# A one-row matmul for the attention's bias, and a maximum over one element for the statistics copy

### What does this kernel compute?

```python
        out = jnp.einsum('bhqk,bkhd->bqhd', attn, V).reshape(b, s, NUM_HEADS * HEAD_DIM)
        return out @ Wo + bo
```

```python
        mean = jnp.mean(x, axis=(0, 2), keepdims=True)
        var = jnp.var(x, axis=(0, 2), keepdims=True)
        xn = (x - mean) * jax.lax.rsqrt(var + BN_EPS)
        x = jax.nn.relu(gamma[None, :, None] * xn + beta[None, :, None])
        x = x.reshape(B, F, N, K)
        return jnp.max(x, axis=-1)
```

### What does the change do?

The bias is no longer added by VectorE: after each of the four products with `wvo`, a second product of a row of ones with row 0 of `bvo` is accumulated into `psM`. The copy of the statistics becomes a maximum over an axis of length one.

```diff
-        a_bias = sem("a_bias")
             def add_attention(t):
                 dve.wait_ge(a_w_ps, t + 1)
-                dve.wait_ge(a_bias, 1)
                 dve.tensor_tensor(x[:, t, :], psM[:, :], x[:, t, :], ALU.add).then_inc(x_up[2], 1)
...
-            dve.wait_ge(pre_sb, 5)
-            dve.tensor_tensor(x[:, :, :], x[:, :, :], bvo[:, :].unsqueeze(1).broadcast_to([P, NT, D]), ALU.add).then_inc(a_bias, 1)
             softmax_top(1)
...
                 dve.bn_aggr(gcur[:, slot, :], gst[:, slot, 0:len(by_vector(last)), :]).then_inc(gcur_up, 1)
                 dve.wait_ge(gcur_up, b + 1)
-                dve.tensor_copy(gagg[:, bass.ds(b, 1), :].rearrange("p a s -> p (a s)"), gcur[:, slot, :]).then_inc(gagg_up, 1)
+                dve.tensor_reduce(gagg[:, bass.ds(b, 1), :].rearrange("p a s -> p (a s)"), gcur[:, slot, :].unsqueeze(2), AX.X, ALU.max).then_inc(gagg_up, 1)
...
                 if t:
                     pe.wait_ge(a_ot_sb, t)
-                    pe.matmul(psM[:, :], uT, wvo[:, :], start=True, stop=True).then_inc(a_w_ps, 1)
+                    pe.matmul(psM[:, :], uT, wvo[:, :], start=True, stop=False)
+                    pe.matmul(psM[:, :], onesrow[:, :], bvo[0:1, :], start=False, stop=True).then_inc(a_w_ps, 1)
```

### What does the profiler show before the change?

One profiled execution on the slowest core, in us unless ns is written; L12 is line 12 of the kernel. 1 busy time (PEld: TensorE's weight loads), 2 busy tenths in 40 slices (PEclk: granted clock), 3 DMA queues, 4 the chain that ended last, 5 costly groups with the idle time before them and its releaser, 6 DMA issues.

```text
span 845.6 us, 19922 instructions
## 1 busy us (share of the span) xinstructions
PE 633.0 (75%) x7375; PEld 277.8 (33%) x7375; DVE 775.4 (92%) x1724; ACT 665.8 (79%) x774; POOL 456.5 (54%) x266
## 2 busy tenths in 40 slices
PE   1586669776868718787876877788777877999688
PEld 0222223544533303233322323333333333444243
DVE  7979999898864999999999999999999999999863
ACT  3899984423399919898998989899898996999811
POOL 3000016010369957999999899899988980000000
PEclk9976668656779968999999899999988898999979
DMA  6344452003150502240504224050522405740001
GB/s 226 103 149 158 147 167 99 3 2 125 76 205 7 207 0 108 102 200 9 208 16 192 115 95 200 8 208 2 206 101 107 205 3 215 271 199 8 26 1 50
DMA packets 20059, 95.80 MB, mean 113 GB/s; under 512 B 7573, under 2 KB 12705, under 8 KB 15882
## 3 DMA queue, kind: packets, MB, share of 16 engines
q1 hardware_dynamic: 19978, 94.59, 29.0%
HBM read 90.13 MB, written 2.88 MB: 110 GB/s over the span
## 4 chain that ended last, share of the span: by engine, by line
DVE 58%; ACT 14%; PE 13%; issue 9%; DMA 2%; DVEq 1%; SPq 1%; POOL 1%; ACTq 0%; POOLq 0%
DVE idx L670 14%; DVE val L665 13%; DVE left L667 11%; ACT hot L1093 7%; DVE xnT L848 6%; PE psG L1423 5%; DVE gagg L855 4%; ACT junk L1132 4%; PE psG L1466 4%; DVE gst L845 3%; DMA pts_dram<-hot 1%; DVE st L615 1%; SPq L348 1%; POOL hot L565 1%; PE psK L1195 1%
## 5 line engine op out<-in xcount | busy, mean ns | idle before, releaser
L1423 PE MATMUL psG<-hot,fcur 128*32 128x512 bf16 x6144 | 387.7, 406 | 119.0 <-ACT hot L1093 104.3
L565 POOL TENSOR_SCALAR hot<-spread,stepb 128x2048 uint8<-128x2048 f16 x216 | 422.9, 1985 | 45.8 <-PE psG L1423 30.6
L1093 ACT ACTIVATE hot<-spread,stepb 128x2048 uint8<-128x2048 f16 x200 | 388.5, 1999 | 0.0
L1423 PEld LDWEIGHTS psG<-hot,fcur 128*32 128x32 bf16 x6144 | 163.8, 101 | 341.3 <-ACT hot L1093 116.3
L670 DVE FIND_INDEX8 idx<-val,key 128x8 uint32<-128x512 f32 x256 | 170.3, 680 | 0.0
L665 DVE MAX8 val<-left 128x8 f32<-128x512 f32 x192 | 122.2, 676 | 0.0
L848 DVE TENSOR_REDUCE xnT<-psG 128x512 f32 (+1 forms) x128 | 86.2, 674 | 20.6 <-ACT junk L1132 20.6
L667 DVE MATCH_REPLACE8 left<-val,left 128x512 f32<-128x512 f32 x128 | 85.3, 672 | 0.0
L1195 PE MATMUL psK<-pts 4*128 4x512 f32 x128 | 70.5, 674 | 18.2 <-DMA pts<-pts_dram 18.2
L835 DVE TENSOR_SCALAR hot<-spread,pos 128x2048 bf16<-128x2048 f16 x96 | 66.2, 746 | 0.1
L526 POOL COPY spread<-wkv 128x512 f32<-128x512 f32 x1 | 0.6, 611 | 113.3 <-DMA hot<-in_L_attn_Wo 113.3
(11 more groups left out here) (256 smaller groups left out, 620.9 us busy)
## 6 DMA issues: line engine op xcount, KB each, us to landing
spread<-idx_dram SPq DMA_DIRECT2D x16, 4096.0 KB, 11.8
spread<-in_ctx SPq DMA_DIRECT2D x16, 1024.0 KB, 4.8
fcur<-feat SPq DMA_DIRECT2D x16, 96.0 KB, 12.8
x<-in_x SPq DMA_DIRECT2D x1, 1024.0 KB, 5.4
hot<-in_L_attn_Wo SPq DMA_DIRECT2D x1, 1024.0 KB
hot<-in_L_attn_mask SPq DMA_DIRECT2D x1, 1024.0 KB, 5.5
hot<-in_L_attn_weight SPq DMA_DIRECT2D x1, 1024.0 KB, 7.7
key<-max_dram SPq DMA_DIRECT2D x16, 64.0 KB, 2.0
```

What stands on the lines that cost most here:

```text
L565: pool.tensor_scalar(low_bytes(i % 2, m), spread[:, slot, RG * D * i:RG * D * (i + 1)], SAT, stepb[:, m:m + 1], ALU.mult, ALU.add).then_in ...
L1093: act.activation(low_bytes(i % 2, m), spread[:, slot, RG * D * i:RG * D * (i + 1)], ACT.Identity, bias=stepb[:, m:m + 1], scale=SAT).then_ ...
L1423: mm = pe.matmul(psG[F * j:F * j + F, i % 4, :], fcur[:, slot, part, m, :], hot[:, i % 2, m, D * j:D * j + D], start=(part == 0 and m == O ...
```

### How fast was the old version?

| | before |
|---|---|
| median of 3 runs | 856.55 us |
| lowest and highest | 843.73 and 892.54 us |
| the profiled execution, its span | 847.56 us, 845.6 us |
| VectorE busy | 775.4 us (92%) |
| ScalarE busy | 665.8 us (79%) |
| TensorE busy | 633.0 us (75%) |
| GpSimd busy | 456.5 us (54%) |
| copies into `gagg`, share of the chain that ended last | 4% |

### Faster or slower?

Run time went down by 3.0%.

The changed kernel takes 817.76 us, median of 4 runs (816.46 to 821.66). The kernel before, run beside it, takes 850.59 us (843.73 to 892.54). The ratio is 0.9695, with a 95% interval of 0.9633 to 0.9756: 3.0% faster. The ratio leaves out the two slow runs of the kernel before (856.55 and 892.54 us, over 1.5% above its fastest); the other two took 843.73 and 844.63 us. The four runs after lie within 5 us of each other.

A forecast was written before the change was run, and what follows sets the result against it. VectorE was taken to lead the attention stage's waits and limit the pair loop (busy 332.7 of 334 us). Sum: 847.6 - 21 (long stall) - 10 (short waits) = 817 us, bias zero; range 808 to 829 us.

The forecast's parts named there:

- The long wait: Statistics copy on VectorE: one run of 21.83 us waits while GpSimd writes; the maximum gives about 21 us back.
- The ten short waits of the pair loop: Statistics copies in the pair loop: ten waits cost about 14 us in all, of which 10 us are kept as gain.
- The limit: Pair loop: GpSimd, busy 317 of 334 us, and ScalarE, busy 310, become the next limit after VectorE.
- The bias, zero within 1 us: Attention stage: 2.3 us removed from VectorE, about 2.7 us added by the last two TensorE products; net zero within 1 us.
- The reading of the wait: Statistics copy: it cannot start while GpSimd is writing, and got in only when GpSimd had run out of freed buffers.

### Why was the prediction right?

The prediction was 817 us, within 808 to 829 us, and faster; measured were 817.76 us. The main cause it named is the one the chip shows: the copy of 128x2 numbers within SBUF was held while GpSimd wrote its blocks, and the maximum isn't. With only the copy replaced by the maximum, and VectorE still adding the bias, the kernel took 810.06 us against 846.85 us for the kernel before in the same rounds. With only the bias moved to TensorE, and the copy kept, it took 853.26 us; with the full change and one useless copy behind each maximum 853.32 us; with the full change but a copy whose source lies in PSUM in place of the maximum 820.86 us.

- **The long wait (21.83 us in one copy), 21 us back.** Right. The prediction reckoned that GpSimd and VectorE both need about 35.7 us for a batch. The time from the first statistics copy to the second fell from 57.28 to 35.63 us, that is 21.7 us.
- **The ten short waits of the pair loop, 14 us, of which 10 would come back.** Right. The nine batches from the second copy on fell from 333.87 to 322.61 us, 11.3 us. The limit was named too: GpSimd, busy 317 of 334 us before, is busy 322.60 of 322.60 us after. ScalarE, also named, still has about 11 us to spare.
- **The bias, zero within 1 us.** Wrong, and the largest miss. The term was 2.3 us saved on VectorE against 2.7 us added on TensorE: 1.3 to 1.4 us for each added product, only the last two of four on the path. No row gave that price; the value products in the prediction's own rows, two instructions with a median of 1059 ns, came to 2.1 us. Measured are 2.1 us for three of the four added products (twice 1056 ns or more) and 1.1 us for the first, and VectorE waited 7.0 us in three of four additions for TensorE, where it had waited 1.8 us in two. The wait went on in the next stage, outside the change, as shown below. The first statistics were 4.9 us late, 7.5 us later than with only the maximum. In medians the bias costs 7.7 us (817.76 against 810.06 us), 10.8 us between the kernel with the copy from PSUM and the one with only the maximum, and about 5 us with the copy kept, where the interval still allows no loss at all.
- **The reading of the wait.** Half right. The prediction let the copy in when GpSimd had run out of freed buffers. That holds for the long waits. The short ones ended where one operation of GpSimd ended and the next began, without a pause: a copy of 380.45 us ended at 382.27 us, the running operation at 382.25 us.
- **The close hit.** It owes something to luck. The sum began at a profiled run of 847.6 us and took off 31 us; the ratio of 0.9695 on runs of about 844 us is a gain of 26 us. Between the profiles the gather gave 32.9 us, a little more than forecast, and the bias took 4.9 us back, which the sum had at nothing. The high starting point hides most of that.

The bias's cost is seen in VectorE's additions of the attention output. The last two of the four, before and after, with the wait in front of each in brackets:

```profile
206.05 0.69 DVE L724 TENSOR_TENSOR x<-psM,x 128x512 f32<-128x512 f32 x1 [1.56 <-PE psM L1376]
...
210.69 0.69 DVE L724 TENSOR_TENSOR x<-psM,x 128x512 f32<-128x512 f32 x1 [0.21 <-PE psM L1376]
```

```profile
204.20 0.69 DVE L722 TENSOR_TENSOR x<-psM,x 128x512 f32<-128x512 f32 x1 [3.55 <-PE psM L1373]
...
211.46 0.69 DVE L722 TENSOR_TENSOR x<-psM,x 128x512 f32<-128x512 f32 x1 [2.84 <-PE psM L1373]
```

In the next stage VectorE waits for the experts' products, before and after:

```profile
217.32 0.17 DVE L780 COPY spread<-psG 128x16 f32<-128x16 f32 x1 [1.38 <-PE psG L1344]
```

```profile
221.04 0.17 DVE L776 COPY spread<-psG 128x16 f32<-128x16 f32 x1 [4.33 <-PE psG L1340]
```

With only the maximum there is no such wait. So of the 7.5 us by which the first statistics come later than there, 2.3 us are lost by the last addition of the attention (211.46 against 209.21 us), and about 4 us in this one wait.

The granted clock goes with it. The window of the attention's second half, first in the kernel with only the maximum:

```profile
188.00:211.00 23.00, 15.47 (x182) 10.13 (x181) 20.29 (x50) 7.75 (x16) 0.00 (x0) 0.73 0.32 126
```

and in the kernel after, with the first added product and the long stretch at the lower level below it:

```profile
188.00:211.00 23.00, 18.38 (x159) 8.64 (x159) 15.54 (x37) 6.26 (x14) 0.00 (x0) 0.51 0.43 183
...
185.05:186.18 1.13, 1.13 (x4) 0.37 (x4) 1.13 (x5) 0.00 (x0) 0.00 (x0) 1.00 0.00 0
188.30:225.80 37.50, 31.96 (x219) 20.89 (x219) 24.41 (x68) 11.87 (x23) 1.32 (x1) 0.50 0.27 113
```

TensorE is busy 3 us more for fewer instructions, VectorE 4.8 us less. The granted clock is 0.51 instead of 0.73: that is, nearly all at the lower level, 1.2 of 2.4 GHz; in the 16 us ahead of it the kernel after had been granted 0.79. The first added product, at a granted clock of 1.00, took 1.1 us; the other three, at 0.50, took 2.1 us each. The low level lasts on into the next stage: the products of the experts, outside the change, have a median of 421 ns after and 275 ns with only the maximum. All four profiles with the bias on TensorE show 0.50 to 0.51 from 188 to 211 us, both without it 0.65 and 0.73. That the added products bring the low clock about is argued from this and not shown: the kernel before also has a low stretch ahead of them (172 to 193 us), and in the kernel with the copy from PSUM the low stretch begins at 173 us, before its first added product. What the four have in common is that the clock isn't back at the upper level at any time from 189 to 225 us.

The Trainium skill, in SBUF — State Buffer, section "Who interferes with whom", says that a copy on VectorE that uses both of its port pairs and an instruction of GpSimd shut each other out for a whole instruction, and that the reduction never contends on this chip; VectorE: DVE Perf Modes, section "Why PSUM operands drop a tier", says that this way of copying needs both of VectorE's read ports, and that PSUM has one. The traces agree with the parts on reduction (154 to 156 ns) and on PSUM (159 to 162 ns); which ports a copy takes no trace shows, nor that GpSimd is held in its turn. They differ in how long the copy is held: not one operation of 1.98 us, but up to 21.83 us, the running operation and eleven more; the measurement decides.

### What carries over to other kernels?

A tiny operation with a mean far above its minimum, on an engine that is the limit, is worth a look at what its neighbour is doing; here 37.8 us hid in sixteen copies of two columns. Where GpSimd runs back to back, give VectorE small moves in a form that passed beside it: a maximum over one element, or a copy with its source in PSUM. Moving work off the busiest engine pays only if the receiver isn't the one waited for in that stage: the 2.3 us taken from VectorE came back as a net loss of 5 to 11 us by three comparisons (the smallest within the noise) on TensorE, which was on the path and at half its clock.

### What was not expected?

A held copy doesn't always get in when the running operation ends. GpSimd's operations take 1.98 us each, back to back. Three traces have a copy within SBUF: the kernel before, the one with only the bias moved, and the one with the useless copy behind the maximum. In them 33 copies met GpSimd's operations. The 23 that came 0.06 to 1.60 us after the start of an operation ended with that operation, within 0.05 us. Of the ten that came at 1.69 us or later, three ended one operation later, and seven were held until GpSimd paused, three times 21.7 to 21.8 us and four times 13.73 us. So a copy that came at 1.59 us was over in 0.4 us, and one that came at 1.70 us took 21.8 us. What decides among the late ones stays open: those held came at 1.69 to 1.97 us, those let in at 1.90 to 1.99 us.

Whole runs seem to scatter with it. The three kernels with a copy within SBUF beside GpSimd ran from 841.74 to 897.77 us; the three without from 808.53 to 821.66 us. The top of the first range is three long executions of 19; the 12 without such a copy had none, which is too few to show a cause. Of the long ones only that of 897.77 us left a trace, and it had five long waits.
